# A linear-attention scan in four segments side by side, with first inverses from sums of token products

## What was changed

The 1024 tokens of a batch become four segments of 256 that are scanned side by side, so that one step takes 32 tokens of each of the 16 pairs of batch and segment. The inverses with which segments 1 to 3 start are computed first: sums of token products by TensorE, added up on VectorE, and inverted in four steps of 32 pivots (for three segments). Then eight scan steps follow, each with one whole block of the expert layer between its pivots. A turn has five VectorE operations, on up to 4 x 33 columns. The loop is written out, GpSimd takes the spreading of the matrix for z, and the small products of the step's end are split into tiles of 32 rows and columns.

```diff
+    STEPS, G = 4 + NB, 4
...
+    early = mine - 2 * NE - 1
+    between, seen = {t: [] for t in range(S - 1)}, 0
+        if e == "D":
+            t = seen * 9 // early if seen < early else 9 + (seen - early) * (S - 11) // (2 * NE + 1)
+            between[t].append((name, n))
+            seen += 1
+
+    def block_of(q):
+        return q - 4 if q >= 4 else None
...
+            for n in range(6):
+                for b in range(B):
+                    last = nc.tensor.transpose(ps[:, 1 + n, at[b]], st.u[:, b, n * P:(n + 1) * P], c.ident[:, :])
+                last.then_inc(s["ls_t_ps"], 1)
+            for g in range(3):
+                bank = (7, 0, 1)[g]
+                pe.wait_ge(s["ls_ut0"], g + 1)
+                pe.wait_ge(s["ls_ut1"], g + 1)
+                for b in range(B):
+                    for n in (2 * g, 2 * g + 1):
+                        last = nc.tensor.matmul(ps[:, bank, at[b]], ut[:, n, b, :], ut[:, n, b, :], start=(n % 2 == 0), stop=(n % 2 == 1))
+                last.then_inc(s["ls_g_ps"], 1)
+            pe.wait_ge(s["ls_w"], 16 * LOADS)
+
+            for q in range(STEPS):
+                it = block_of(q)
+                segments = range(1, G) if it is None else range(G)
+                if it is None:
+
+                    pe.wait_ge(s["ls_a"], 3 + 4 * q)
                     for b in range(B):
+                        last = nc.tensor.matmul(ps[quad[b], 0, P:4 * P], c.ident[:, 32 * q:32 * q + 32],
+                                                a[:, b, 1:G, :].rearrange("p g e -> p (g e)"), start=True, stop=True,
+                                                tile_position=(0, 32 * b))
+                    last.then_inc(s["ls_sel"], 1)
+                else:
+                    u = columns(st.u, it)
+                    if it:
+                        pe.wait_ge(s["ls_zc"], it)
+                    for b in range(B):
+                        pe.wait_ge(s["ls_a"], 3 + 4 * (q - 1) + b + 1)
+                        for g in range(G):
+                            last = nc.tensor.matmul(ps[:, 1, (b * G + g) * S:(b * G + g + 1) * S], a[:, b, g, :], u[:, b, g, :],
+                                                    start=True, stop=True)
+                    last.then_inc(s["ls_vt_ps"], 1)
+                    for g in range(G):
+                        for b in range(B):
+                            last = nc.tensor.matmul(ps[quad[b], 0, at[g]], u[:, b, g, :], a[:, b, g, :], start=True, stop=True,
+                                                    tile_position=(0, 32 * b))
+                    last.then_inc(s["ls_sel"], 1)
+                    pe.wait_ge(s["ls_vt"], it + 1)
+                    for g in range(G):
+                        for b in range(B):
+                            last = nc.tensor.matmul(ps[quad[b], 2, g * S:(g + 1) * S], vt[:, b, g, :], u[:, b, g, :],
+                                                    start=True, stop=True, tile_position=(0, 32 * b))
+                    last.then_inc(s["ls_s_ps"], 1)
+                    for e, name, n in steps:
+                        if e == "P":
+                            expert(it, name, n)
+                if it is None:
+                    pe.wait_ge(s["ls_v"], q + 1)
+                else:
+                    pe.wait_ge(s["ls_vc"], q + 1)
+                pe.wait_ge(s["ls_m"], q + 1)
+                for g in segments:
+                    for b in range(B):
+                        last = nc.tensor.matmul(ps[quad[b], 0, at[g]], mt[quad[b], 0, g, :], v[quad[b], g, :], start=True, stop=True,
+                                                tile_position=(32 * b, 32 * b))
+                last.then_inc(s["ls_w_ps"], 1)
+                pe.wait_ge(s["ls_dm"], q + 1)
+                for g in segments:
+                    for b in range(B):
+                        last = nc.tensor.matmul(ps[quad[b], 2, at[g]], mt[quad[b], 1, g, :], v[quad[b], g, :], start=True, stop=True,
+                                                tile_position=(32 * b, 32 * b))
+                last.then_inc(s["ls_w2_ps"], 1)
+                if it is not None:
+                    pe.wait_ge(s["ls_mz"], it + 1)
+                    for g in range(G):
+                        last = nc.tensor.matmul(ps[:, 1, at[g]], v[:, g, :], mz[:, g, :, :].rearrange("p b i -> p (b i)"),
                                                 start=True, stop=True)
+                    last.then_inc(s["ls_z_ps"], 1)
+                    pe.wait_ge(s["me_hs"], up("me_hs", it, 2 * NE - 1))
+                pe.wait_ge(s["ls_wb"], q + 1)
+                pe.wait_ge(s["ls_w2b"], q + 1)
+                for g in segments:
                     for b in range(B):
+                        last = nc.tensor.matmul(ps[:, 3 + b, at[g]], w[quad[b], g, :], wi[quad[b], g, :], start=True, stop=True,
+                                                tile_position=(32 * b, 0))
+                last.then_inc(s["ls_a_ps"], 1)
 
...
+        @block.gpsimd
+        def _(pool):
+            pool.wait_ge(s["ls_w"], 16 * LOADS)
+            for it in range(NB):
+                pool.wait_ge(s["ls_dm"], 4 + it + 1)
+                nc.gpsimd.tensor_tensor(mz[:, :, :, :], mt[:, 1, :, :].unsqueeze(2).to_broadcast([P, G, B, S]),
+                                        diag[:, :, :].unsqueeze(1).to_broadcast([P, G, B, S]), ALU.mult).then_inc(s["ls_mz"], 1)
 
...
-                    for t in range(S - 1):
-
-                        cols = slice(t, S + t + 1)
-                        shuffled = nc.vector.stream_shuffle(row[:, cols], f[:, cols], [t] * S)
-                        shuffled.then_inc(s["ls_step"], 1)
-                        for e, name, n in place.get(sub * (S - 1) + t, []):
-                            if e == "D":
-                                expert(it, name, n)
-                        dve.wait_ge(s["ls_step"], 2 * (sub * (S - 1) + t) + 1)
-                        nc.vector.tensor_scalar(step[:, cols], row[:, cols], f[:, t:t + 1], below[:, t:t + 1],
-                                                ALU.mult, ALU.mult).then_inc(s["ls_step"], 1)
-                        link(nc.vector.reciprocal(r[:, t:t + 1], row[:, t:t + 1]))
-                        dve.wait_ge(s["ls_step"], 2 * (sub * (S - 1) + t) + 2)
-                        link(nc.vector.scalar_tensor_tensor(f[:, cols], step[:, cols], r[:, t:t + 1], f[:, cols],
-                                                            ALU.mult, ALU.add))
-
...
+            for n in range(1, 6, 2):
+                dve.wait_ge(s["ls_t_ps"], n + 1)
+                nc.vector.tensor_copy(ut[:, n, :, :].rearrange("p b e -> p (b e)"), ps[:, 1 + n, :]).then_inc(s["ls_ut1"], 1)
+            dve.wait_ge(s["ls_w"], 16 * LOADS)
+            dve.sem_inc(s["me_done"], 1)
+            for g in range(1, G):
+                bank = (7, 0, 1)[g - 1]
+                dve.wait_ge(s["ls_g_ps"], g)
+                if g > 1:
+                    dve.wait_ge(s["ls_a"], g - 1)
+                before = c.ident[:, :].unsqueeze(1).to_broadcast([P, B, P]) if g == 1 else a[:, :, g - 1, :]
+                nc.vector.tensor_tensor(a[:, :, g, :], ps[:, bank, :].rearrange("p (b e) -> p b e", b=B), before, ALU.add
+                                        ).then_inc(s["ls_a"], 1)
+            link(nc.vector.tensor_scalar(neg[:, :], eye[:, :], -1.0, None, ALU.mult))
+            link(nc.vector.tensor_copy(f[:, :, S:2 * S], eye[:, :].unsqueeze(1).to_broadcast([P, G, S])))
+
+            turns = 0
+            for q in range(STEPS):
+                it = block_of(q)
+                lo = 1 if it is None else 0
+                n = G - lo
+                if it is None:
+                    k = slice(32 * q, 32 * q + 32)
+                    dve.wait_ge(s["ls_sel"], q + 1)
+                    link(nc.vector.tensor_copy(f[:, 1:G, 0:S], ps[:, 0, :].rearrange("p (g e) -> p g e", g=G)[:, 1:G, k]))
+                    dve.sem_inc(s["ls_f"], 1)
+                    dve.wait_ge(s["ls_vc"], q + 1)
+                    nc.vector.tensor_copy(v[:, 1:G, k], neg[:, :].unsqueeze(1).to_broadcast([P, n, S])).then_inc(s["ls_v"], 1)
+                else:
+                    dve.wait_ge(s["ls_s_ps"], it + 1)
+                    link(nc.vector.tensor_tensor(f[:, :, 0:S], ps[:, 2, 0:G * S].rearrange("p (g t) -> p g t", g=G),
+                                                 eye[:, :].unsqueeze(1).to_broadcast([P, G, S]), ALU.add))
+                for t in range(S - 1):
+                    cols = slice(t, S + t + 1)
+                    nc.vector.stream_shuffle(row[:, lo:G, cols], f[:, lo:G, cols], [t] * S).then_inc(s["ls_step"], 1)
+                    turns += 1
+                    if it is not None:
+                        for name, number in between[t]:
+                            expert(it, name, number)
+                    dve.wait_ge(s["ls_step"], turns)
+                    link(nc.vector.reciprocal(r[:, lo:G, t:t + 1], row[:, lo:G, t:t + 1]))
```

(125 more changed lines are left out.)

## The program it belongs to

```python
A0 = eye(H) per batch; M0 = zeros
def step(carry, qkv):
    A, M = carry
    q, k, v = qkv
    s_t = sum(k * q)
    u = k / (norm(k) + EPS)
    Au = einsum('bij,bj->bi', A, u)
    denom = 1 + sum(u * Au)
    A = A - einsum('bi,bj->bij', Au, Au) / denom
    z = Au / denom
    M = M + einsum('bi,bj->bij', v, s_t * z)
    return (A, M), einsum('bij,bj->bi', M, q)
_, O = scan(step, (A0, M0), qkv)          # over the 1024 tokens
...
h = gelu(einsum('nc,efc->enf', xf, w1), approximate=False)   # 8 experts, F = 256, top 2
y = einsum('enf,ecf->enc', h, w2)
out = einsum('enc,ne->nc', y, comb)
```

## Baseline

| what | value |
|---|---|
| median of 3 executions | 5381.5 us (5374.56 to 5392.1) |
| the profiled execution's own time | 5371.03 us |
| its span | 5369.2 us |
| mean granted TensorE clock over the span | 0.826 |
| busy: TensorE, VectorE, ScalarE, GpSimd | 3835.6, 3007.7, 1961.3, 722.0 us |
| first scan operation on VectorE to the last update of A | 3932 to 5269 us of the span |

### Profiler output for the unedited kernel

The page is one execution under the profiler, slowest core; times in us unless marked ns, Lnnn a source line. Parts: engine busy times, 40 slices in busy tenths (PEclk is TensorE's granted clock), DMA queues, the critical chain, the costliest instruction groups (busy, mean ns, idle before and its releaser), DMA issues. The chain is left out here.

```text
span 5369.2 us, 61937 instructions
## 1 busy us (share of the span) xinstructions
PE 3835.6 (71%) x20217; PEld 1608.0 (30%) x20217; DVE 3007.7 (56%) x8624; ACT 1961.3 (37%) x4112; POOL 722.0 (13%) x780
## 2 busy tenths in 40 slices
PE   4899998799999869993798774674534554345547
PEld 1222222355555524441222221352211221112223
DVE  5678784455555434442121222478567777777775
ACT  0577677366666612220565442231101111111110
POOL 1232322233334200001111110000000000000000
PEclk6899999899999989996898886796656666566668
DMA  2223220200010000002233343000000000000000
GB/s 69 63 61 76 66 58 21 69 20 19 16 24 16 16 31 0 0 0 43 32 55 76 59 76 62 22 0 4 3 19 1 0 0 0 0 0 0 0 0 16
DMA packets 85802, 147.45 MB, mean 27 GB/s; under 512 B 20578, under 2 KB 36490, under 8 KB 83298
## 3 DMA queue, kind: packets, MB, share of 16 engines
q1 hardware_dynamic: 71234, 116.33, 10.5%
q10 hardware_dynamic: 7104, 18.35, 1.4%
q0 software_dynamic: 7168, 9.19, 0.7%
HBM read 105.40 MB, written 26.21 MB: 25 GB/s over the span
## 5 line engine op out<-in xcount | busy, mean ns | idle before, releaser
L679 DVE TENSOR_REDUCE fa_mx<-ps 128x2 f32<-128x1024 f32 x512 | 600.6, 1218 | 147.8 <-PE ps L554 145.3
L649 ACT ACTIVATE fa_pt<-ps 128x512 f32<-128x512 f32 x1024 | 533.9, 603 | 180.1 <-PE ps L575 177.5
L1882 ACT ACTIVATE gq_pt<-ps 128x512 f32<-128x512 f32 (+2 forms) x752 | 367.2, 583 | 474.2 <-PE ps L1794 323.6
L2783 PE MATMUL ps<-ls_vb,ls_mz 128*128 128x128 f32 x64 | 22.3, 446 | 425.4 <-DVE ls_mz L2939 425.4
L575 PE MATMUL ps<-fa_q,fa_k 75*128 75x512 bf16 x1024 | 314.0, 389 | 13.0 <-DMA fa_q<-fa_mp 7.6
L1793 PE MATMUL ps<-gq_far,gq_eye 128*128 128x384 bf16 (+2 forms) x304 | 124.3, 411 | 264.9 <-DMA gq_q<-ga_scratch 173.4
L2930 DVE TENSOR_SCALAR ls_stepb<-ls_row,ls_f,ls_below 128x33 f32<-128x33 f32 x992 | 297.0, 299 | 24.3
L1981 DVE TENSOR_SCALAR gq_otb<-ps 128x384 f32<-128x384 f32 (+2 forms) x76 | 45.2, 603 | 434.3 <-PE ps L1809 338.4
L2934 DVE SCALAR_TENSOR_TENSOR ls_f<-ls_stepb,ls_rall,ls_f 128x33 f32<-128x33 f32 x992 | 251.4, 253 | 40.4 <-DVE ls_rall L2932 3.1
L584 PE MATMUL ps<-fa_pt,fa_vt 128*9 128x512 f32 x2048 | 270.3, 600 | 0.5 <-ACT fa_otb L638 0.4
L2758 PE MATMUL ps<-me_hsb,me_w 128*128 128x512 f32 x256 | 176.5, 777 | 102.8 <-DVE me_hsb L2902 102.8
(11 more groups left out here) (425 smaller groups left out, 7571.8 us busy)
## 6 DMA issues: line engine op xcount, KB each, us to landing
gq_q<-ga_scratch SPq DMA_DIRECT2D x72, 256.0 KB
fa_q<-fa_scratch SPq DMA_DIRECT2D x144, 64.0 KB
fa_k<-fa_scratch SPq DMA_DIRECT2D x144, 64.0 KB
fa_qm<-fa_scratch SPq DMA_DIRECT2D x256, 32.0 KB
fa_km<-fa_scratch SPq DMA_DIRECT2D x256, 32.0 KB
fa_rs<-fa_ratio POOLq DMA_DIRECT2D x128, 64.0 KB, 2.5
wa_vlow<-wa_v SPq DMA_DIRECT2D x16, 512.0 KB, 4.4
fa_scratch<-fa_qp SPq DMA_DIRECT2D x24, 256.0 KB, 2.7
```

The lines of the kernel that those rows point to most:

```text
L649: nc.scalar.activation(pt[:, rr % 2, j, :], ps[:, 4 + n % 3, :], ACT.Exp, scale=scale).then_inc(s["fa_exp"], 1)
L679: nc.vector.tensor_reduce(mx[:, G % 2, t, 2 * two:2 * two + 2, i], pair(at), AX, ALU.max, negate=True).then_inc(s["fa_dve"], 1)
L1882: nc.scalar.activation(pt[0:nk, R % 2, j, 0:4 * nq], ps[0:nk, n % 4, 0:4 * nq], ACT.Exp, scale=float(8) ** -0.5).then_inc(s["gq_exp"], 1)
```

## Timing with the edit

Faster: a run takes 6.9% less time than it did.

The kernel after takes 5009.98 us (median of 3, 5007.56 to 5012.44) against 5381.5 us: the ratio is 0.9308 with a 95% interval of 0.9282 to 0.9333, 371.5 us less by the medians. The profiled execution's span is 5010.6 us, with a granted TensorE clock of 0.846 as its mean.

The account below looks back on a forecast made before the run. A chain of dependent VectorE operations per pivot was taken to bind the scan. Eight steps (816), four starting steps (220) and token products (20) sum to 1056 against 1337 us, 281 saved: 5095 us, range 4970 to 5210.

Parts of the forecast that it names:

- forecast saving of 281: Whole scan: 1056 us forecast after the change against 1337 before, 281 us saved.
- fewer dependent turns on VectorE: Scan: the chain of a pivot's VectorE operations binds; turns cut from 992 to 372, each dearer.
- Fewer hand-overs between the engines: Experiments' rival, kernel before: hand-overs at group starts and ends set the time; halving turns saves under 200 us.
- A wider turn: One pivot's five VectorE operations and five hand-overs of 40 ns: 1.49 us a turn, 46 us a step.
- Four starting steps: Ahead of the eight scan steps: four at 55 us give 220.
- 20 us for the token products: Token products and their sums in the scan: 20 us.
- A scan step: One of eight: 46 us turns, 21 expert VectorE work, 6 work at the ends, 29 waiting; 102 us.
- The waits: VectorE waiting at a step's ends, experts' waits included: about 29 us, from 9.4 us idle a group before.
- the forecast's 1337 us for the scan before: Kernel before's scan: 32 groups at 41.8 us each, 9.4 of them idle.
- The case in which TensorE sets the pace and the kernel ends slower: Expert weighings: sixteen last 82 instead of 41 us, step ends double, about 5460 us; chance of slower 0.03.
- The forecast's price for TensorE at the full clock: Weighing's two large products and half a spread: 2.8 us where a pair takes 1.12, against 5.1 where 2.08.

## Afterwards

### Why the prediction was right, and what in it was mis-sized

The forecast was 5095 us with a range of 4970 to 5210; the measured 5009.98 us lies in it, nearer its lower end. (The kernel before's 5381.5 us less the forecast saving of 281 is 5100; the other 5 us are not accounted for.) In the order of the argument:

1. **The main cause is that there are fewer dependent turns on VectorE, and it was forecast so.** A turn is the handful of small VectorE operations that eliminate one pivot, each fed by the one before. Before, 992 turns of 0.93 us made 922 us. After, 248 turns of 1.49 us and 124 of about 1.38 us (in the starting steps, which find the first inverses, on three segments) make 541, 381 us less, and the scan lost 389.5; what else was gained and paid nearly cancels. VectorE's busy time in the scan fell from 1035.5 to 665.8 us while its idle time stayed near 300. With half the turns left out of the kernel before, and nothing else, its scan lost 333.5 us; with half left out of the kernel after, 163.9. Fewer hand-overs between the engines are not the main cause: the idle time in the scan fell by only 20 us, although 32 chained groups became 12 steps. VectorE's waits at the ends of the groups went from 153.8 to 103.7 us, but its waits inside the expert layer's work from 13.7 to 112.8, because fewer turns are left to hide them.

2. **A wider turn was forecast at 1.49 us, and the trace shows 1.49.** The forecast's own terms add up to 1.47: its five operations to 1270 ns where 1302 were measured, and its five hand-overs to 200 ns where some 185 were, so the hundredth is in part luck. With the operations of each turn on one segment alone VectorE had 106 us less to do and the scan lost 85 us, so in the turns the other segments cost no more than that.

3. **Four starting steps at 55 us and 20 us for the token products were forecast.** They took 211.9 (53 each) and 15.7 us, together 5% less than the 240. These 228 us are the price of running the segments side by side.

4. **A scan step was forecast at 102 us, and this is the mis-sized term.** A step took 91.25 us on the mean of the first seven. Of the 102, 67 were VectorE work and 35 hand-overs and waits; measured are 61.3 busy and 30.0 idle. The amount of work was nearly right: the instructions of a step add up to 66.2 us. But VectorE's operations that do not need each other overlap, and the forecast put that at nothing. At 4231.96 us of the trace after, a shuffle starts and takes 0.31; the weighing behind it starts at 4232.16, 0.11 before the shuffle's end, and the reciprocal that needs the shuffle starts at 4232.75, 0.09 before the weighing's end. Over a step that comes to 4.9 us (66.2 less 61.3). The waits came to 24.7 us a step by the idle column, (51.3 + 27.5 + 15.4 + 15.7 + 45.5 + 25.1 + 17.4) / 8, where 29 were estimated. Over eight steps, 734 us in place of 816, this is 82 of the 108 us by which the scan's gain beat the forecast of 281. Another 12 come from point 3, and 14 from the few microseconds at both edges of the scan that the forecast's 1337 us for the scan before left out (1351.1 with them). The loop, written out with nothing else changed, is worth some 26 us (16 to 36); its cost was inside the 1337 us, so it needed no term of its own.

5. **The case in which TensorE sets the pace and the kernel ends slower did not happen, but it was nearer than it looks.** It needed each large product of the expert layer to take 2.08 us, as some do at a granted clock of 0.50, throughout. In all eight steps the clock rises to 1.00 at about the third of the sixteen weighings, and behind that a product takes 1.0 to 1.1 us (in the first step with TensorE busy 32.3 of 34 us). The waits of the weighings, 51.3 us in all, lie for the most part ahead of that rise: 36 us at the first three weighings of the steps. The forecast's price for TensorE at the full clock, 2.8 us a weighing, was too high (and sixteen of them are 45 us, not the 41 that it used): with half the turns left out, TensorE was busy without a gap by the profile and took 4.69 us for two, and with each turn on one segment alone it took the same (9.36 for four). The kernel after takes 4.89 us for two, so behind the third weighing it is already within 4% of TensorE's floor. That is why the kernel after with half its turns left out saved only 164 us of the scan where its turns made up 262, and its weighings waited 137.3 us in place of 51.3.

6. **Of the 389.5 us in the scan the profiled span shows 358.6, and the medians 371.5.** In this trace the scan starts 27.1 us later than in the trace before, in stages whose program text is the same, and the output stage is 3.8 us longer. In three traces with the scan as it was before (the kernel itself, with half its turns, with its loop written out) that start lies at 3918.7 to 3929.4 us, in three with the new scan at 3926.9 to 3947.4. The ranges overlap, so whether the change has a part in it stays open; it was not tried by itself.

### What to carry to other kernels

Where a recurrence runs as many small dependent VectorE operations, count the links of the chain first: an operation on 132 columns cost 297 ns and one on 33 columns 194 ns, so four independent recurrences side by side in the free dimension cost such an operation half as much again, not four times as much, and even 228 us of extra work to make them independent paid. Work that was hidden between the links of a long chain must fit into the shorter one: compare its pace on the other engines with the new period before counting on more (here TensorE's 4.69 us against the kernel's 4.89 for two weighings).

### What the runs showed of the hardware

- Mean times of the turn's sum, a VectorE tensor_tensor on fp32, were 194 ns at 33 columns (the run with each turn on one segment), 262 at 99 and 297 at 132 (the kernel after): about 160 ns fixed and 1.04 ns a column. The Trainium skill, "VectorE: DVE Perf Modes", section "The TRN2 errata", gives (N + 151) / 0.96 ns for the addition, with 512 and 2048 elements as the sizes where it holds. An estimate from it is 192, 260 and 295 ns here: the traces agree within about 1%, far below those sizes.
- An operation that waits for the one just before it started 0.03 to 0.04 us after its end; one that did not started 0.09 to 0.11 us before it. In the timeline of the kernel before the reciprocal (L2932) needs only the shuffle and starts at 4401.85, while the scale ends at 4401.94; the multiply-add needs the reciprocal, which ends at 4402.00, and starts at 4402.04. From shuffle to shuffle it is 0.93 us, a turn of the kernel before:

```profile
4401.41 0.19 DVE L2924 STREAM_SHUFFLE ls_row<-ls_f 128x33 f32<-128x33 f32 x1
4401.64 0.30 DVE L2930 TENSOR_SCALAR ls_stepb<-ls_row,ls_f,ls_below 128x33 f32<-128x33 f32 x1
4401.85 0.15 DVE L2932 RECIPROCAL ls_rall<-ls_row 128x1 f32<-128x1 f32 x1
4402.04 0.26 DVE L2934 SCALAR_TENSOR_TENSOR ls_f<-ls_stepb,ls_rall,ls_f 128x33 f32<-128x33 f32 x1
...
4402.34 0.19 DVE L2924 STREAM_SHUFFLE ls_row<-ls_f 128x33 f32<-128x33 f32 x1
```

- In the end of a step, at a granted clock of 1.00, sixteen TensorE products of 32 columns with full 128 x 128 weights took 3.73 us (L2805), and sixteen of 32 columns with weights of 128 x 32, placed in the four column quarters of the array, 0.48 (L2816). In the first the weight loads were busy for 3.65 of the 3.73 us. How much of the difference is the smaller loads and how much is the four quarters working side by side was not tried.
- TensorE was granted half of its clock (0.50, 1.2 GHz) through the starting steps, where it was busy 24.7 of 211.9 us. In the first scan step it had 0.50 while it was busy 9.6 of 27 us (4184 to 4211) and still through the next 8.6 us, busy 7.9 of them; from the third weighing on it had 1.00 (2.4 GHz).
